# Sixteen more warm-up matmuls, three more fills, and ScalarE weighing four of eight expert outputs in 14 pairs of tiles in place of 4

### What does this kernel compute?

```python
x = x + conv_ref(ln_c(x), ...)          # spatial and channel gating from Gram matrices
t = to_tokens(x)                        # 64 x 784 tokens of 128 channels
t = t + ffn_ref(ln_t(t), router_w, router_b, expert_w, expert_b)
x = from_tokens(t, x)

def ffn_ref(x, router_w, router_b, expert_w, expert_b):     # E = 8 experts, K = 2
    router_probs = softmax(x @ router_w + router_b)
    top_p, top_i = top_k(router_probs, 2)
    top_p = top_p / sum(top_p)
    expert_out = einsum('bnd,edc->bnec', x, expert_w) + expert_b
    gathered = take_along_axis(expert_out, top_i[..., None], axis=2)
    return einsum('bnk,bnkc->bnc', top_p, gathered)
```

### Which lines change?

Sixteen matmuls on ones stand ahead of the first fill. There are six fills: two ahead of the first real work, one among the first transposes, and three among the expert matmuls of unit 1. ScalarE weighs four outputs in 3, 6, 3 and 2 pairs of the units in place of 1, 3, 0 and 0. The order lists and the banks are new; `small` is loaded ahead of the second unit's images, and the expert weights ahead of the wide ones.

```diff
+WARM_UP = 16
 FILL = 4
-FILLS = 3
+FILLS = 6
-BY_ACT = ("333343", "343434", "333333", "3333333")
+BY_ACT = ("343443", "444444", "334434", "3443333")
...
 SP_ORDER = """
-load.0/0 load.1/0 load.0/1 load.1/1 small_in/0 wggs_in/0 load.0/2 load.1/2 load.0/3 wide_in/0 load.1/3 expert_in/0
+load.0/0 load.1/0 small_in/0 load.1/1 load.0/1 wggs_in/0 load.0/2 load.1/2 expert_in/0 wide_in/0 load.1/3 load.0/3
...
 PE_ORDER = """
-fill.0/0 fill.1/0 fill.2/0 y.0.0/0 y.1.0/0 y.0.1/0 y.1.1/0 tp.0/0 tp.1/0 tt.0/0 tt.1/0 gx/0 mix/0
...
+fill.0/0 fill.1/0 y.0.0/0 y.1.0/0 fill.2/0 y.0.1/0 y.1.1/0 tp.0/0 tp.1/0 tt.0/0 tt.1/0 gx/0 mix/0 y.0.0/1 y.1.0/1
...
+low.5/1 fill.3/0 y2.2/2 high.4/1 high.5/1 y2.3/2 low.6/1 low.7/1 logit/2 fill.4/0 low.8/1 rlogit/2 low.9/1 high.6/1
+fill.5/0 high.7/1 high.8/1 high.9/1 low.10/1 low.11/1 low.0/2 high.10/1 low.1/2 high.11/1 low.2/2 high.0/2 low.3/2
...
             pe.wait_ge(sem("ones_set"), 1)
+            for _ in range(WARM_UP):
+                nc.tensor.matmul(banks[0][:, 0:T], ones[:, :], ones[:, :], start=True, stop=True)
             def fill(k, u):
```

More of the change, by code:

```diff
@@ L121 @@
 rstd1.0/0 rstd1.1/0 rstd1.2/1 tp_low.0/0 tp_low.1/0 rstd1.2/2 wide_low.0/0 tp_low.0/1 tp_low.1/1 wide_low.1/0
[L122 to L125, removed]
@@ L126 @@
-x_low.1/3 add.2/2 x_low.2/3 add.3/2 add.4/2 add.5/2 add.0/3 add.1/3 x_low.3/3 add.2/3 add.3/3 add.4/3 add.5/3 add.6/3
+x1_low.0/0 x1_low.1/0 rstd1.2/3 tp_low.0/2 tp_low.1/2 x1_low.0/1 x1_low.1/1 x2_add/0 rstd2.2/0 x1_low.0/2 x1_low.1/2
+tp_low.0/3 tp_low.1/3 x_low.0/0 x_low.1/0 x2_add/1 rstd2.2/1 x_low.2/0 x1_low.0/3 x1_low.1/3 add.0/0 x_low.3/0
+x2_add/2 add.1/0 x_low.0/1 add.2/0 x_low.1/1 rstd2.2/2 add.3/0 x_low.2/1 add.4/0 add.5/0 x_low.3/1 add.0/1 x2_add/3
+add.1/1 x_low.0/2 rstd2.2/3 x_low.1/2 add.2/1 add.3/1 x_low.2/2 add.4/1 x_low.3/2 add.5/1 add.0/2 x_low.0/3 add.1/2
@@ L127 @@
+x_low.1/3 x_low.2/3 add.2/2 x_low.3/3 add.3/2 add.4/2 add.5/2 add.0/3 add.1/3 add.2/3 add.3/3 add.4/3 add.5/3 add.6/3
 """
 ACT_ORDER = """
[L129 to L152, removed]
@@ L153 @@
-gate_low.2/2 gate_low.3/2 gate_low.4/2 x_high.0/3 gate_low.5/2 y2_copy.2/3 y2_copy.3/3 gate_low.6/2 x_high.1/3
-logit_copy/3 gate_low.7/2 gate_low.8/2 router_exp/3 x_high.2/3 gate_low.9/2 gate_low.10/2 gate_low.11/2 gate_low.0/3
-gate_low.1/3 gate_low.2/3 gate_low.3/3 x_high.3/3 gate_low.4/3 gate_low.5/3 gate_low.6/3 gate_low.7/3 gate_low.8/3
+norm1_high/0 y_copy.0.0/0 y_copy.1.0/0 y_copy.0.1/0 y_copy.1.1/0 tp_relu.0/0 tp_relu.1/0 norm1_high/1 tp_high.0/0
+tp_high.1/0 gx_relu.0/0 y_copy.0.0/1 y_copy.1.0/1 y_copy.0.1/1 y_copy.1.1/1 joint_relu.0.0.0/0 joint_relu.0.0.1/0
@@ new lines @@
+joint_relu.0.1.0/0 joint_relu.0.1.1/0 joint_relu.1.0.0/0 joint_relu.1.0.1/0 gx_relu.1/0 joint_relu.1.1.0/0
+joint_relu.1.1.1/0 tp_relu.0/1 tp_relu.1/1 hid_relu.0/0 tp_high.0/1 hid_relu.1/0 tp_high.1/1 norm1_high/2 gx_relu.0/1
+y_copy.0.0/2 space_exp/0 y_copy.1.0/2 gx_relu.1/1 y_copy.0.1/2 y_copy.1.1/2 joint_relu.0.0.0/1 x1_high.0/0
+joint_relu.0.0.1/1 joint_relu.0.1.0/1 joint_relu.0.1.1/1 tp_relu.0/2 x1_high.1/0 joint_relu.1.0.0/1 rest_high/0
+tp_relu.1/2 joint_relu.1.0.1/1 hid_relu.0/1 joint_relu.1.1.0/1 joint_relu.1.1.1/1 chan_relu.0/0 tp_high.0/2
@@ new lines @@
+norm1_high/3 chan_relu.1/0 tp_high.1/2 gram_copy.0/0 hid_relu.1/1 chan_relu.2/0 gram_copy.1/0 gx_relu.0/2 space_exp/1
+jc_relu/0 y_copy.0.0/3 y_copy.1.0/3 x1_high.0/1 x1_high.1/1 hc_relu/0 rest_high/1 y_copy.0.1/3 gx_relu.1/2
+channel_exp/0 cg_rest/0 chan_relu.0/1 y_copy.1.1/3 joint_relu.0.0.0/2 joint_relu.0.0.1/2 joint_relu.0.1.0/2
+joint_relu.0.1.1/2 joint_relu.1.0.0/2 joint_relu.1.0.1/2 joint_relu.1.1.0/2 joint_relu.1.1.1/2 tp_relu.0/3
+chan_relu.1/1 tp_high.0/3 norm2_high/0 tp_relu.1/3 hid_relu.0/2 gram_copy.0/1 hid_relu.1/2 gram_copy.1/1 tp_high.1/3
@@ new lines @@
+y2_copy.0/0 y2_copy.1/0 chan_relu.2/1 jc_relu/1 y2_copy.2/0 space_exp/2 y2_copy.3/0 x1_high.0/2 x_high.0/0 x1_high.1/2
+hc_relu/1 rest_high/2 x_high.1/0 gx_relu.0/3 x_high.2/0 channel_exp/1 logit_copy/0 gx_relu.1/3 cg_rest/1 chan_relu.0/2
+joint_relu.0.0.0/3 joint_relu.0.0.1/3 joint_relu.0.1.0/3 joint_relu.0.1.1/3 joint_relu.1.0.0/3 chan_relu.1/2
+x_high.3/0 joint_relu.1.0.1/3 joint_relu.1.1.0/3 router_exp/0 gram_copy.0/2 norm2_high/1 gram_copy.1/2 chan_relu.2/2
+joint_relu.1.1.1/3 gate_low.0/0 gate_low.1/0 hid_relu.0/3 gate_low.2/0 hid_relu.1/3 jc_relu/2 y2_copy.0/1 y2_copy.1/1
@@ new lines @@
+gate_low.3/0 space_exp/3 hc_relu/2 y2_copy.2/1 y2_copy.3/1 x1_high.0/3 channel_exp/2 gate_low.4/0 logit_copy/1
+cg_rest/2 x1_high.1/3 rest_high/3 gate_low.5/0 gate_low.6/0 x_high.0/1 chan_relu.0/3 x_high.1/1 gate_low.7/0
+chan_relu.1/3 gate_low.8/0 gate_low.9/0 x_high.2/1 router_exp/1 gram_copy.0/3 gram_copy.1/3 chan_relu.2/3 norm2/2
+gate_low.10/0 jc_relu/3 gate_low.11/0 gate_low.0/1 x_high.3/1 hc_relu/3 channel_exp/3 gate_low.1/1 cg_rest/3
+y2_copy.0/2 norm2_high/2 gate_low.2/1 y2_copy.1/2 gate_low.3/1 gate_low.4/1 gate_low.5/1 x_high.0/2 y2_copy.2/2
@@ new lines @@
+y2_copy.3/2 gate_low.6/1 logit_copy/2 gate_low.7/1 x_high.1/2 gate_low.8/1 x_high.2/2 gate_low.9/1 x_high.3/2
+norm2_high/3 gate_low.10/1 router_exp/2 norm2/3 gate_low.11/1 gate_low.0/2 gate_low.1/2 y2_copy.0/3 gate_low.2/2
+y2_copy.1/3 y2_copy.2/3 x_high.0/3 y2_copy.3/3 gate_low.3/2 gate_low.4/2 logit_copy/3 x_high.1/3 x_high.2/3
+gate_low.5/2 gate_low.6/2 x_high.3/3 gate_low.7/2 gate_low.8/2 router_exp/3 gate_low.9/2 gate_low.10/2 gate_low.11/2
+gate_low.0/3 gate_low.1/3 gate_low.2/3 gate_low.3/3 gate_low.4/3 gate_low.5/3 gate_low.6/3 gate_low.7/3 gate_low.8/3
@@ L174 @@
-low.2/3 low.3/3 high.0/3 high.1/3 high.2/3 high.3/3 low.4/3 low.5/3 high.4/3 low.6/3 high.5/3 low.7/3 low.8/3 high.6/3
-high.7/3 high.8/3 high.9/3 low.9/3 low.10/3 high.10/3 high.11/3 low.11/3 low.12/3 high.12/3
+fill.0/0 fill.1/0 y.0.0/0 y.1.0/0 fill.2/0 y.0.1/0 y.1.1/0 tp.0/0 tp.1/0 tt.0/0 tt.1/0 gx/0 mix/0 y.0.0/1 y.1.0/1
+y.0.1/1 y.1.1/1 joint.0.0/0 joint.0.1/0 joint.1.0/0 joint.1.1/0 centre/0 tp.0/1 hid.0/0 tp.1/1 hid.1/0 tt.0/1 tt.1/1
+y.0.0/2 gx/1 zs/0 mix/1 zt/0 y.1.0/2 y.0.1/2 y.1.1/2 joint.0.0/1 joint.0.1/1 joint.1.0/1 joint.1.1/1 gx/2 tp.0/2
@@ new lines @@
+tp.1/2 hid.0/1 tt.0/2 chan.0/0 chan.1/0 tt.1/2 hid.1/1 gram/0 chan.2/0 y.0.0/3 gram_turn/0 y.1.0/3 zs/1 jc/0 y.0.1/3
+zt/1 mix/2 hc/0 tp.0/3 cz/0 chan.0/1 cgb/0 y.1.1/3 joint.0.0/2 joint.0.1/2 joint.1.0/2 joint.1.1/2 chan.1/1 hid.0/2
+tp.1/3 hid.1/2 gram/1 chan.2/1 gram_turn/1 y2.0/0 y2.1/0 y2.2/0 tt.0/3 zs/2 jc/1 tt.1/3 zt/2 y2.3/0 hc/1 gx/3 logit/0
+mix/3 cz/1 chan.0/2 cgb/1 rlogit/0 joint.0.0/3 joint.0.1/3 joint.1.0/3 joint.1.1/3 chan.1/2 high.0/0 low.0/0 low.1/0
+gram/2 chan.2/2 gram_turn/2 low.2/0 jc/2 hid.0/3 hid.1/3 y2.0/1 y2.1/1 low.3/0 high.1/0 zs/3 hc/2 zt/3 y2.2/1 y2.3/1
@@ new lines @@
+low.4/0 low.5/0 cz/2 logit/1 high.2/0 high.3/0 high.4/0 cgb/2 high.5/0 low.6/0 chan.0/3 rlogit/1 low.7/0 high.6/0
+chan.1/3 low.8/0 low.9/0 high.7/0 gram/3 chan.2/3 gram_turn/3 high.8/0 high.9/0 low.10/0 jc/3 low.11/0 low.0/1
+high.10/0 high.11/0 hc/3 low.1/1 cz/3 high.0/1 high.1/1 y2.0/2 low.2/1 cgb/3 high.2/1 low.3/1 low.4/1 y2.1/2 high.3/1
+low.5/1 fill.3/0 y2.2/2 high.4/1 high.5/1 y2.3/2 low.6/1 low.7/1 logit/2 fill.4/0 low.8/1 rlogit/2 low.9/1 high.6/1
+fill.5/0 high.7/1 high.8/1 high.9/1 low.10/1 low.11/1 low.0/2 high.10/1 low.1/2 high.11/1 low.2/2 high.0/2 low.3/2
@@ L176 @@
+high.1/2 y2.0/3 y2.1/3 high.2/2 y2.2/3 y2.3/3 low.4/2 high.3/2 logit/3 high.4/2 high.5/2 rlogit/3 low.5/2 low.6/2
+low.7/2 low.8/2 high.6/2 high.7/2 low.9/2 low.10/2 high.8/2 high.9/2 high.10/2 high.11/2 low.11/2 low.0/3 high.0/3
+low.1/3 low.2/3 low.3/3 high.1/3 high.2/3 high.3/3 high.4/3 low.4/3 low.5/3 low.6/3 high.5/3 low.7/3 high.6/3 high.7/3
+low.8/3 high.8/3 low.9/3 high.9/3 low.10/3 high.10/3 low.11/3 high.11/3 low.12/3 high.12/3
 """
 DVE_ORDER = """
-stats1.0/0 moments1.0/0 stats1.1/0 moments1.1/0 bias1.0/0 norm1/0 bias1.1/0 stats1.2/1 moments1.2/1 scales/0 bias1.2/1
@@ L179 @@
[L179 to L183, removed]
@@ L184 @@
-mix_high/3 route1/0 czmin/1 rest_low/2 cgate/1 route2/0 gates/0 x1_gate.0/1 mix_low/3 x1_gate.1/1 x2_add_high/1
-stats2.2/1 moments2.2/1 bias2.2/1 norm2/1 gate_high.0/0 gate_high.1/0 zmin/3 gain/3 x1.0/3 x1.1/3 x1_rest/3 czmin/2
-gate_high.2/0 cgate/2 x1_gate.0/2 rest_low/3 route1/1 x1_gate.1/2 x2_add_high/2 stats2.2/2 moments2.2/2 gate_high.3/0
-gate_high.4/0 route2/1 bias2.2/2 gate_high.5/0 gate_high.6/0 gate_high.7/0 gates/1 gate_high.8/0 gate_high.9/0
-gate_high.10/0 gate_high.11/0 gate_high.0/1 czmin/3 gate_high.1/1 cgate/3 gate_high.2/1 x1_gate.0/3 gate_high.3/1
@@ L189 @@
-x1_gate.1/3 gate_high.4/1 gate_high.5/1 x2_add_high/3 stats2.2/3 gate_high.6/1 moments2.2/3 route1/2 gate_high.7/1
-bias2.2/3 gate_high.8/1 gate_high.9/1 route2/2 gate_high.10/1 gates/2 gate_high.11/1 gate_high.0/2 gate_high.1/2
-gate_high.2/2 gate_high.3/2 gate_high.4/2 gate_high.5/2 gate_high.6/2 route1/3 gate_high.7/2 gate_high.8/2 route2/3
```

(34 more changed lines are left out.)

28 lines of the change are left out of this document (21 added, 7 removed).

### What did one profiled run look like?

The page is one execution under the profiler, slowest core; times in us unless marked ns, Lnnn a source line. Parts: engine busy times, 40 slices in busy tenths (PEclk is TensorE's granted clock), DMA queues, the critical chain, the costliest instruction groups (busy, mean ns, idle before and its releaser), DMA issues. The chain is left out here.

```text
span 227.9 us, 4720 instructions; the slowest of 8 cores (224.4 to 227.9 us)
## 1 busy us (share of the span) xinstructions
PE 207.2 (91%) x1528; PEld 162.1 (71%) x1528; DVE 170.4 (75%) x590; ACT 163.3 (72%) x421; POOL 132.8 (58%) x118
## 2 busy tenths in 40 slices
...
GB/s 153 287 256 384 307 46 0 0 3 0 0 3 0 4 0 3 0 4 1 0 3 0 4 0 0 49 6 42 47 26 23 6 40 47 50 46 46 46 50 58
DMA packets 3864, 11.63 MB, mean 51 GB/s; under 512 B 432, under 2 KB 560, under 8 KB 3600
## 3 DMA queue, kind: packets, MB, share of 16 engines
...
## 5 line engine op out<-in xcount | busy, mean ns | idle before, releaser
L699 ACT ACTIVATE part<-bank,gv 128x128 f32<-128x128 f32 x155 | 44.2, 382 | 19.9 <-PE bank L968 15.8
L1271 DVE SCALAR_TENSOR_TENSOR part<-bank,gv,part 128x128 f32<-128x128 f32 x196 | 54.6, 341 | 1.9 <-PE bank L968 1.5
L966 PE MATMUL bank<-weh,xh 128*128 128x512 f32 x98 | 42.2, 430 | 1.5 <-DVE part L1271 1.4
L511 POOL TENSOR_TENSOR part<-part 128x512 f32<-128x512 f32 (+1 forms) x25 | 31.6, 1265 | 18.1 <-DVE part L1271 18.1
L968 PE MATMUL bank<-weh,xl 128*128 128x512 f32 x98 | 39.8, 406 | 0.0
L967 PE MATMUL bank<-wel,xh 128*128 128x512 f32 x98 | 39.7, 405 | 0.0
L860 PE MATMUL bank<-x1h,wch 128*128 128x256 f32 (+1 forms) x120 | 30.3, 289 | 0.0
L528 ACT ACTIVATE j<-bank,small 32x384 f32<-32x384 f32 (+5 forms) x48 | 29.7, 675 | 0.4
L861 PE MATMUL bank<-x1h,wcl 128*128 128x256 f32 (+1 forms) x120 | 29.6, 283 | 0.0
L966 PEld LDWEIGHTS bank<-weh,xh 128*128 128x128 f32 x98 | 19.4, 198 | 8.3 <-issue 5.3
L501 POOL TENSOR_TENSOR xl<-xl_f,xh 128x384 fp32r<-128x384 f32 (+1 forms) x16 | 17.1, 1074 | 12.5 <-ACT xh L679 11.7
(11 more groups left out here) (160 smaller groups left out, 450.1 us busy)
## 6 DMA issues: line engine op xcount, KB each, us to landing
...
```

What stands on the lines that cost most here:

```text
L511: nc.gpsimd.tensor_tensor(own[:, :, 0:2, :], own[:, :, 0:2, :], own[:, :, 2:4, :], ALU.add)\
L699: last = nc.scalar.activation(part[:, place, e, :], bank(f"low{i}", u)[:, e * C:(e + 1) * C], ACT.Copy, scale=gv[u % 2][:, cell(i), e:e + 1])
L966: nc.tensor.matmul(dst, xh[o][:, own], weh[:, half], start=True, stop=False)
L1271: return nc.vector.scalar_tensor_tensor(out=sums[:, place, :], in0=src, scalar=weight[:, e:e + 1], in1=onto, op0=ALU.mult, op1=ALU.add)
```

### What were the times without the change?

| | |
|---|---|
| median of three (lowest to highest) | 228.76 us (228.44 to 228.81) |
| the profiled execution: time, span of its slowest core | 229.64 us, 227.9 us |
| busy: PE, DVE, ACT, POOL | 207.2, 170.4, 163.3, 132.8 us |
| granted TensorE clock, median of die 0 and of die 1 | 0.956, 0.975 |
| spans of the eight cores | 224.4 to 227.9 us |

### Faster or slower?

The kernel needs nearly the same time, 0.27% less.

The changed kernel takes 228.12 us against 228.68 us (medians of 22 runs each); the ratio is 0.9973, with a 95% interval of 0.9965 to 0.9982, so it is 0.6 us faster.

What follows compares the result with a forecast made beforehand. TensorE was taken to bound the kernel nearly throughout, with VectorE as full in the late expert stage. 228.8 us minus 1.3 (head) plus 0.4 (late stage) gave 227.9 us, range 225.6 to 230.4 us, 8 times in 10.

Steps and rivals of the forecast that it cites:

- the two parts of that term: Late expert stage: freed TensorE gaps, 2.7 us, against three added fills, 3.1 us; together plus 0.4 us.
- The longer warm-up takes 1.3 us off the head: Head: warm-up in TensorE's idle time keeps the clock up; two pieces each 0.77 us shorter, 1.3 us off.
- VectorE's relief of 6.8 us frees TensorE's late gaps of 2.7 us: Late stage: 20 weighings of 341 ns leave VectorE, 6.8 us; can free TensorE's gaps of 1.8 and 0.9 us.
- The three fills among the expert matmuls cost 3.1 us: Late stage: three fills add 24 TensorE instructions at half of 0.26 us, 3.1 us.
- Nothing changes in the tail: Tail: weighing by three and three final adds stay, so no change in time.
- The rival, GpSimd full and the clock down, to 230.3 us: Late stage: ten more GpSimd adds, 6.3 us, hold up ScalarE; clock under 1.00; 230.3 us; chance of slower 0.36.

### Why was the prediction right or wrong?

The time was forecast at 227.9 us, faster, and is 228.12 us against 228.68 us before, a ratio of 0.9973. The sum came out, in good part by luck. The first matmul on `wggs` ends the head, the last matmul ends the body, and the start of GpSimd's last add ends the tail. By the median core, read where the expert stage ran at full clock, the head became 1.3 us shorter, as forecast, but the warm-up, which was to do it, has little part in that. The body became 0.1 us longer (forecast 0.4), though neither of the two parts of that term did what it was to do. The tail became 0.5 us longer (forecast nothing).

The main cause of the gain is that the new order lists and the new split work as a pair. With the old split in the new lists the kernel took 232.69 us against 228.63 (ratio 1.0175); with the new split alone in the old lists 230.05 us (1.0063); with both, 0.9973. VectorE shows why the lists need the split: it was busy for 170.4 us in the kernel before, for 177.0 us with the new lists and the old split, and for 171.1 us with both. Where a core's clock was full, the last matmul starts at 217.5 us in place of 218.8, and GpSimd's end behind it gives back 0.5 of those 1.3 us.

- **The longer warm-up takes 1.3 us off the head.** The size came out, the carrier failed. The first matmul on `wggs` did start 1.3 us earlier (19.2 in place of 20.5 us), but with the warm-up alone added the kernel took 228.41 against 228.63 us (0.9988) and that start was not earlier, 21.0 us. With the warm-up alone taken out of the changed kernel, the median core of a die at full clock took 224.8 us against 225.65 us of the kernel before on the same die, no smaller a gain than that of the whole change. Its last matmul started 0.3 us later than in three variants with the warm-up on that die, so a few tenths may be the warm-up's. It does double the rate of the first transposes on four of eight cores of the changed kernel, 0.84 us for six in place of 1.51. But in the new lists about two thirds of a late head are made up for in the body, and with the warm-up, the early `small` load and a fill between the transposes put into the kernel before, seven of eight cores had the fast transposes and the time stayed (228.47 against 228.37 us). There ScalarE waited 3.25 us for the scaling of `small`, which the new lists of VectorE have earlier.
- **VectorE's relief of 6.8 us frees TensorE's late gaps of 2.7 us.** The relief was over-priced and did not free them by itself. The 20 weighings were counted at their length of 341 ns, but they overlap: the relief measured 4.3 us with the split alone (166.1 us busy in place of 170.4) and 5.9 us within the new lists. With the split alone changed, VectorE had 35.6 us of work from 160 to 200 us in place of 38.3, and TensorE did less there, not more (36.3 against 37.3 us). In the changed kernel VectorE ended up as busy as before, since the new lists made its other work 6.6 us longer. Its instructions with two SBUF operands more often fell behind one of GpSimd's there: the masked product of the leftover tokens took 0.41 us with GpSimd idle and 1.9 us on average in the changed kernel's four, in place of 0.96. It is 3.8 of the 6.6 us; that the rest has the same cause is likely from the kinds of instruction that grew, and not shown one by one.
- **The three fills among the expert matmuls cost 3.1 us.** Their size was right, 3.3 us, their cost is nil. Without them TensorE waited 2.6 to 3.3 us for VectorE in place of 0.9, and the median core of the full-clock die stayed at 224.8 us, as in the variant on that die that has the fills and lacks the warm-up. Fills that stand in front of a wait for a bank are free; the prediction put them on a TensorE with no gap.
- **Nothing changes in the tail.** Failed. The last pairs' own adds are the same, but GpSimd, with adds of 0.74 us in five more late pairs, arrives there with a backlog: its last add starts 4.9 us behind the last matmul in place of 4.4. With those five adds left out it was 3.7 us, and the median core took 223.5 us, 1.3 less than without the warm-up on the same die. The adds alone do not make the longer tail: with the new split in the old lists, whose last matmul starts at 219.9 us, it stayed at 4.4 us.
- **The rival, GpSimd full and the clock down, to 230.3 us.** Half of it came. GpSimd's ten adds took 7.4 us, not 6.3, and it became the last chain (19% of the span, without a pause from 180 us). It did hold up ScalarE, which waited 8.0 us for room in `part` in place of 1.0, but that did not move the last matmul: with the five late adds left out it started no earlier. The granted clock stayed at 1.00 on every core from 120 to 216 us. A chain that is busy from end to end is not worth its length: 3.5 us off it gave 1.3.

What stays open is what makes the head of the new lists earlier, and how the 1.3 us would divide without it. On most cores of the changed kernel and its variants an early head goes with a body of 198.6 us or more and a late one with 197.7 (an exception is core 4 of the changed kernel, 20.5 and 198.6), so the two are not independent. With the warm-up taken out the head ends at 20.2 us, nearly as late as the 20.5 us of before, and the body is then 0.5 us shorter than before, so some of the gain is the lists' and the split's behind the head. No run has the new lists for head or body alone.
